# One core, two local layers: SyncE's five transfers of a turn in another order

## The chip, the cores and the metric

The kernel runs on one core of one Trainium2 chip, as one program. The metric is the device time of one execution in microseconds (us). Engines are named as in the profile: PE (matrix products and transposes), PEld (its weight loads), DVE (vector work), ACT (activations and copies), POOL (GpSimd) and SP (SyncE, which here does nothing but issue transfers and wait ahead of them). Each engine works through its own list of instructions strictly in order. All transfers that this text speaks of are issued by SP, so one that waits also holds back every transfer behind it in SP's list.

## The reference

The input is 16 batches of 512 tokens with 128 features. First comes global attention with 16 heads, a residual and a layer norm. Then come two local layers (attention in windows of 64 tokens with the window before, 8 heads, and a gated feed-forward part), again with a residual and a layer norm around both. Cut to what the change touches:

```
x = layernorm(2 * x + attention(x))              # "base" of the last residual
for l in range(2):
    h = shift_token(x)                           # 2nd half of the features comes from the token before
    q, k, v = heads(h @ wqkv[l]);  q, k = rotary(l2norm(q) * qs, l2norm(k) * ks)
    x = x + local_attention(q, k, v) @ wo[l]     # each window sees itself and the one before
    h = shift_token(x);  h = (h - mean) / sqrt(var + 1e-5) * g + b
    a, g = split(h @ w1[l] + b1[l]);  x = x + (a * gelu(g)) @ w2[l] + b2[l]
out = layernorm(base + x)
```

## The kernel before, in words

The program has two stages. `global_attention` takes about 1900 us. `local_layers` takes the rest, and the change lies in it.

**Turns.** The local stage runs 32 batch passes n = 0 to 31, where 0 to 15 are the batches in the first local layer and 16 to 31 the same in the second. It is a software pipeline written out by hand: every engine has a function `step(s, l)`, called a turn here, which calls that engine's pieces for several batches at once. `at(s, k)` is batch s - k, or none where that batch isn't there; `@if_there` then drops the piece. `layer_at(s, k, l)` is that batch's layer. Turns are plain code at the start, around the border of the two layers and at the end, and a loop in between.

**A batch's way, as far as SP is in it:**

- `load_x(n)` (L923, three transfers by `shift_tokens`, L99 to L101) brings batch n from `work` into `x_slot`, with the second half of the features moved down by one token. It waits until PE has taken the batch before it (`xT_ready`), and in the second layer until the first has written the batch (`x_written`). PE's `turn_x(n)` reads the slot in turn n.
- `mix_v(n)` (L935, L936) copies the values `v` to `v_mix`, moved by one window, after ACT's four copies `take_v` (`v_taken`). PE's `weigh_v(n, 0)` waits for it, late in turn n + 1.
- DVE's `add_mid(n)` (L1459, turn n + 3) writes the middle residual `x_mid`. `shift_mid(n)` (L91 to L93, by `shift_halves`) copies it to `h2_in`, which the profile calls `late`, with the second half moved by one token. DVE's `mid_moments(n)` (L1469, L1473, same turn) waits for it; the statistics go to POOL's `deviations`, whose results POOL needs ahead of `to_unit`, which feeds PE's next transposes of q and k, and ACT ahead of `norm_mid`.
- POOL's `add_base(n)` (L1651) adds to `x_mid` what the residual needs: in the first layer a bias, in the second what `load_resid(n)` (L950) has fetched from `resid` in memory. `load_resid(n)` waits until `add_base(n - 1)` has read the one slot (`mid_b_done`). `add_mid(n)` on DVE waits for the same `add_base(n - 1)`.
- `store_out(n)` (L958, second layer only) writes the batch after ACT's `norm_out(n)` (L1319, turn n + 6).

**SP's order before**, in its turn s: `mix_v(s-3)`, `store_out(s-7)`, `shift_mid(s-4)`, `load_resid(s-3)`, `load_x(s)`. SP's turn s runs beside the turn s - 1 of the other engines. Ahead of the first local turn SP loads the small weights, and then waits for two stores of the global stage (`ln_done`, `base_stored`).

Of the kernel before, what the change touches and what calls it, by code (L numbers as in the profile page):

```python
# [19 lines left out]
NB, SEQ = 16, 512  # L20
# [14 lines left out]
LSTEPS = LAYERS * NB  # L35
# [53 lines left out]
def shift_halves(sp, to, source, done):  # L89

    sp.dma_start(to[:, 0, :, :], source[:, 0, :, :]).then_inc(done, 16)  # L91
    sp.dma_start(to[1:P, 1, :, :], source[0:P - 1, 1, :, :]).then_inc(done, 16)
    sp.dma_start(to[0:1, 1, 1:TILES, :], source[P - 1:P, 1, 0:TILES - 1, :]).then_inc(done, 16)  # L93


def shift_tokens(sp, to, source, done):

    half = P // 2
    sp.dma_start(to[:, :, 0:half], source[:, :, 0:half]).then_inc(done, 16)  # L99
    sp.dma_start(to[1:P, :, half:P], source[0:P - 1, :, half:P]).then_inc(done, 16)  # L100
    sp.dma_start(to[0:1, 1:TILES, half:P], source[P - 1:P, 0:TILES - 1, half:P]).then_inc(done, 16)  # L101
# [658 lines left out]
def wait_apart(engine, semaphore, value, passed):  # L760


    engine.wait_ge(semaphore, value)
    engine.sem_inc(passed, 1)
# [19 lines left out]
def at(s, k, end=LSTEPS):  # L784

    if isinstance(s, int):
        return s - k if 0 <= s - k < end else None
    return s - k if k else s


def layer_at(s, k, l):

    return (s - k) >> 4 if isinstance(s, int) else l


def is_first(n):

    return isinstance(n, int) and n == 0
# [25 lines left out]
def local_layers(nc, block, ctx, sems, bank, resid, work, ident, kept, wqkv, wo, w2, b2, out):  # L824
# [8 lines left out]
    def sem(name):  # L833
        return sems.enter_context(nc.semaphore(name))
# [9 lines left out]
    y_taken, ln_done, base_stored = kept["y_taken"], kept["ln_done"], kept["base_stored"]  # L844
# [63 lines left out]
    passed_sp, passed_dve, passed_pool = sem("passed_sp2"), sem("passed_dve2"), sem("passed_pool2")  # L908
# [8 lines left out]
    def seq_tiles(store, n):  # L917
        return store[:, bass.ds((n & (NB - 1)) * TILES, TILES), :]

    @block.sync  # L920
    def _(sp):
        rows = out.rearrange("b (t p) d -> b p t d", p=P)

        @if_there
        def load_x(n):
            if is_first(n):
                return
            wait_apart(sp, x_written, n + 1, passed_sp)
            wait_apart(sp, xT_ready, n, passed_sp)
            shift_tokens(sp, x_slot, seq_tiles(work, n), x_loaded)  # L930

        @if_there
        def mix_v(n):
            wait_apart(sp, v_taken, 4 * n + 4, passed_sp)
            sp.dma_start(v_mix[0:WIN, :, :], v[0:WIN, :, :]).then_inc(v_mixed, 16)  # L935
            sp.dma_start(v_mix[WIN:P, 1:TILES, :], v[WIN:P, 0:TILES - 1, :]).then_inc(v_mixed, 16)  # L936

        @if_there
        def shift_mid(n):
            wait_apart(sp, mid_done, n + 1, passed_sp)  # L940
            if not is_first(n):
                wait_apart(sp, h2_done, n, passed_sp)
            shift_halves(sp, h2_in, x_mid, shifted)

        @if_there
        def load_resid(n, l):
            if l == 0:
                return
            wait_apart(sp, mid_b_done, n, passed_sp)
            sp.dma_start(resid_slot[:, :, :].rearrange("p t d -> p (t d)"),  # L950
                         resid[bass.ds(n - NB, 1)].rearrange("b p c -> p (b c)")).then_inc(resid_loaded, 16)

        @if_there
        def store_out(n, l):
            if l == 0:
                return
            wait_apart(sp, out_done, n - NB + 3, passed_sp)
            sp.dma_start(rows[bass.ds(n - NB, 1)].rearrange("b p t d -> p (b t) d"), out_slot[:, :, :]).then_inc(stored, 16)  # L958

        def load_attention():  # L960
            wait_apart(sp, attn_split, 1, passed_sp)
            sp.dma_start(wqkv_in[:, :], wqkv[1]).then_inc(attn_in, 16)

        def load_small():
            for l in range(LAYERS):
                sp.dma_start(wo_l[:, l, :, :], wo[l].rearrange("(c p) d -> p c d", p=P)).then_inc(out_w, 16)
            for l in range(LAYERS):
                for c in range(3):
                    sp.dma_start(w2_l[0:SIZES[c], l, c, :], w2[l, c * CHUNK:c * CHUNK + SIZES[c], :]).then_inc(down_w, 16)
            sp.dma_start(b2_l[:, :], b2[0].partition_broadcast(P)).then_inc(down_w, 16)  # L970

        def step(s, l):
            mix_v(at(s, 3))
            store_out(at(s, 7), layer_at(s, 7, l))
            shift_mid(at(s, 4))
            load_resid(at(s, 3), layer_at(s, 3, l))
            load_x(at(s, 0))

        wait_apart(sp, y_taken, STEPS, passed_sp)
        load_small()  # L980
        load_attention()
        wait_apart(sp, ln_done, 16 * NB, passed_sp)
        wait_apart(sp, base_stored, 16 * NB, passed_sp)
        step(0, 0)
        for s in range(1, 8):
            step(s, 0)
        with sp.Fori(8, NB) as s:
            step(s, 0)
        for s in range(NB, NB + 8):
            step(s, 1)  # L990
        with sp.Fori(NB + 8, LSTEPS) as s:
            step(s, 1)
        for s in range(LSTEPS, LSTEPS + 7):
            step(s, 1)
        wait_apart(sp, stored, 16 * NB + 16, passed_sp)

# [720 lines left out]
```

## Time and profile before

| | |
|---|---|
| time, median of 3 runs (lowest to highest) | 3375.34 us (3372.43 to 3377.64) |
| the profiled execution: its time / span of the trace | 3376.83 us / 3375.0 us |
| granted clock of PE, mean | 0.974 of full speed |
| PE / PEld / DVE / ACT / POOL busy | 93% / 65% / 69% / 68% / 53% of the span |
| local stage | from about 1881 us to the end |
| a turn of the first local layer, 2234.59 to 2274.76 us | 40.17 us, PE busy 39.19 us |
| a turn of the second local layer, 3195.81 to 3245.03 us | 49.22 us, PE busy 41.21 us |

A busy share is an average over both stages. What a change of the local stage is worth is read from single turns. A row of the timeline gives the start and the length of an instruction, the engine, the line and, in brackets, how long the engine stood idle before it and what ended that. A transfer's row stands under "SPq" and shows how long its issue took, not when the data landed. In the waits, the columns are the waiting engine, its line, whom it waited for, the total in us, how many times, and the longest.

### The profile page before, as it was taken

The page shows a single profiled execution, that of the slowest core. Times are in us where ns is not written, and L with a number is a line of the kernel's source. Part 1 is how long each engine was busy: PE and PEld are TensorE (multiplying, and loading weights), DVE is VectorE, ACT ScalarE, POOL GpSimd, SP SyncE. Part 2 cuts the span into 40 slices and gives each one's busy share as a digit, 9 for nine tenths or more (in the row PEclk, how much of TensorE's full clock was granted, in tenths as well). Part 3 has the DMA queues.
Part 4 walks back from the last instruction along what each step waited for, and adds up shares of the span by engine and source line. Part 5 has one row for each costly group of instructions (what it writes and reads, how often), then busy time and mean ns, then how long its engine had stood idle before and what let it go on. Part 6 is the DMA issues. An engine that isn't in the chain of part 4 may idle for free.

```text
span 3375.0 us, 76018 instructions
## 1 busy us (share of the span) xinstructions
PE 3133.4 (93%) x25688; PEld 2188.5 (65%) x25752; DVE 2340.2 (69%) x4232; ACT 2285.3 (68%) x6196; POOL 1785.7 (53%) x2282
## 2 busy tenths in 40 slices
PE   7999999999999999999999689999999888888886
PEld 4666656656666666666666467777777666666675
DVE  5777767767777777777777567777777676566573
ACT  5666666666666666666666368777777676666674
POOL 2444444434434443444344577777777565566563
PEclk9999999999999999999999899999999999899998
DMA  4000000000000000000000111111111111111111
GB/s 115 5 11 10 1 11 11 4 9 10 11 3 11 11 11 1 11 11 4 4 8 10 44 35 37 35 34 36 35 41 27 42 44 28 44 46 29 42 44 40
DMA packets 95338, 81.54 MB, mean 24 GB/s; under 512 B 47538, under 2 KB 84412, under 8 KB 92988
## 3 DMA queue, kind: packets, MB, share of 16 engines
q1 hardware_dynamic: 95036, 77.80, 9.2%
q8 instruction: 155, 2.54, 0.3%
q14 instruction: 147, 1.20, 0.1%
HBM read 19.08 MB, written 8.39 MB: 8 GB/s over the span
## 4 chain that ended last, share of the span: by engine, by line
PE 69%; DVE 10%; DMA 7%; SPq 6%; issue 5%; POOL 1%; ACT 1%; DVEq 0%; POOLq 0%; ACTq 0%
PE bank L322 15%; PE bank L340 14%; PE bank L313 13%; PE bank L1001 8%; PE bank L262 8%; DMA late<-x_mid 6%; PE bank L350 3%; SPq L101 3%; PE bank L1093 2%; DVE rot_sin L1407 2%; DVE rot L1403 2%; PE bank L1037 1%; PE bank L1045 1%; DVE sumsq L1417 1%; SPq L91 1%
## 5 line engine op out<-in xcount | busy, mean ns | idle before, releaser
L658 POOL TENSOR_SCALAR probs<-probs,rec 128x512 f32<-128x512 f32 x1024 | 696.4, 694 | 971.1 <-DVE rec L449 952.7
L598 ACT ACTIVATE probs<-bank,negmax 128x512 f32<-128x512 f32 x1024 | 692.3, 684 | 320.6 <-DVE negmax L444 299.8
L444 DVE TENSOR_REDUCE negmax<-bank 128x2 f32<-128x1024 f32 x512 | 622.9, 1217 | 368.1 <-PE bank L313 368.1
L322 PEld LDWEIGHTS bank<-ident,probs 128*128 128x128 f32 x4096 | 453.3, 141 | 226.3 <-issue 168.4
L322 PE MATMUL bank<-ident,probs 128*128 128x128 f32 x4096 | 574.4, 278 | 12.0 <-issue 9.4
L340 PE MATMUL bank<-probsT,v 128*64 128x512 f32 x2048 | 497.7, 607 | 0.9 <-DVE late L474 0.9
L313 PE MATMUL bank<-kT,qT 64*128 64x512 f32 x3072 | 464.5, 419 | 1.8 <-DVE kT L439 1.4
L592 ACT ACTIVATE probsT<-bank 128x512 f32<-128x512 f32 x512 | 305.9, 597 | 225.9 <-PE bank L322 225.9
L313 PEld LDWEIGHTS bank<-kT,qT 64*128 64x128 f32 x3072 | 268.0, 186 | 228.6 <-issue 124.4
L1562 POOL TENSOR_TENSOR rot<-rot,rot_sin 128x1024 f32<-128x1024 f32 x128 | 303.8, 2374 | 175.8 <-DVE rot_sin L1407 172.1
L453 DVE COPY probsT<-bank 128x512 f32<-128x512 f32 x512 | 351.2, 686 | 39.2 <-PE bank L322 24.7
L1263 ACT ACTIVATE probs<-bank,negmax 128x128 f32<-128x128 f32 x1024 | 360.0, 383 | 17.2 <-DVE negmax L1434 15.6
L1001 PE MATMUL bank<-wqkv_parts,hT 128*128 128x512 f32 x1152 | 320.0, 414 | 13.8 <-DVE hT L1389 8.2
L1637 POOL TENSOR_TENSOR probs<-probs,rec 128x1024 f32<-128x1024 f32 x128 | 242.8, 1897 | 53.0 <-DVE rec L1440 50.4
L340 PEld LDWEIGHTS bank<-probsT,v 128*64 128x64 f32 x2048 | 125.1, 136 | 215.7 <-issue 215.7
L262 PE MATMUL bank<-x_parts,w_parts 128*128 128x512 f32 x768 | 244.2, 426 | 9.9 <-DVE x_parts L433 7.3
L1001 PEld LDWEIGHTS bank<-wqkv_parts,hT 128*128 128x128 f32 x1152 | 207.6, 193 | 67.3 <-DVE rot_sin L1407 7.4
L1630 POOL TENSOR_TENSOR rot<-rot,rnorm 128x1024 f32<-128x1024 f32 x128 | 241.1, 1915 | 0.5 <-POOLq L1623 0.5
L1263 ACT ACTIVATION_READ_ACCUMULATOR probs<-bank,negmax 128x1 f32 x1024 | 228.7, 223 | 0.0
L1093 PE MATMUL bank<-probsT,v_mix 128*64 128x64 f32 x2048 | 151.0, 248 | 73.0 <-DMA v_mix<-v 66.3
L598 ACT ACTIVATION_READ_ACCUMULATOR probs<-bank,negmax 128x1 f32 x1024 | 206.2, 201 | 0.0
L1407 DVE TENSOR_TENSOR rot_sin<-bank,table 128x256 f32<-128x256 f32 x512 | 190.6, 413 | 0.0
(120 smaller groups left out, 5285.0 us busy)
## 6 DMA issues: line engine op xcount, KB each, us to landing
v_mix<-v SPq DMA_DIRECT2D x32, 512.0 KB, 4.6
v_mix<-v SPq DMA_DIRECT2D x32, 384.0 KB, 6.0
x_slot<-in_L_attn_x SPq DMA_DIRECT2D x16, 256.0 KB, 2.9
work<-in_L_attn_x SPq DMA_DIRECT2D x8, 512.0 KB, 7.3
work<-late SPq DMA_DIRECT2D x16, 256.0 KB, 2.4
resid<-late SPq DMA_DIRECT2D x16, 256.0 KB, 2.1
x_slot<-work SPq DMA_DIRECT2D x32, 128.0 KB
late<-x_mid SPq DMA_DIRECT2D x32, 128.0 KB
```

Source lines behind the costliest of these rows:

```text
L262: last = nc.tensor.matmul(bank[:, PROJ, :], stationary(a), moving(b), start=(j == 0), stop=(j == len(PARTS) - 1))
L313: last = nc.tensor.matmul(bank[:, 2 * (t % 2) + h, :], qT[rows, u, a, t * P:(t + 1) * P], kT[rows, u, b, :], start=(j == 0), stop=(j == le ...
L322: last = nc.tensor.transpose(bank[:, 4 + h, k * P:(k + 1) * P], probs[:, t, h, k * P:(k + 1) * P], ident[:, :])
L340: last = nc.tensor.matmul(bank[DK * h:DK * (h + 1), HEADS_OUT, :], v[:, u, k, at + DK * h:at + DK * (h + 1)], probsT[:, s & 1, h, k, :], s ...
L444: nc.vector.tensor_reduce(negmax[:, t, :], bank[:, 2 * (t % 2):2 * (t % 2) + 2, :], AX_X, ALU.max, negate=True).then_inc(max_ready, 1)
L453: nc.vector.tensor_copy(probsT[:, s & 1, 0, :, t * P:(t + 1) * P], bank[:, 4, :].rearrange("p (k q) -> p k q", q=P)).then_inc(ptA_taken, 1)
L592: nc.scalar.activation(probsT[:, s & 1, 1, :, t * P:(t + 1) * P], bank[:, 5, :].rearrange("p (k q) -> p k q", q=P), ACT.Copy).then_inc(ptB ...
L598: last = nc.scalar.activation(probs[:, t, h, :], bank[:, 2 * (t % 2) + h, :], ACT.Exp, bias=negmax[:, t, h:h + 1], accum_out=sums[:, t, h: ...
L658: nc.gpsimd.tensor_scalar(probs[:, t, h, :], probs[:, t, h, :], rec[:, t, h:h + 1], 1.0, ALU.mult, ALU.mult).then_inc(normed, 1)
L1001: last = nc.tensor.matmul(to, stationary(a), moving(b), start=(j == 0), stop=(j == len(PARTS) - 1))
L1263: last = nc.scalar.activation(probs[:, j % 2, u, :], bank[:, S_AT[j] + h, m * P:(m + 1) * P], ACT.Exp, bias=negmax[:, j % 2, u:u + 1], acc ...
L1562: nc.gpsimd.tensor_tensor(rot[:, t, :], rot[:, t, :], rot_sin[:, t % 2, :], ALU.add).then_inc(rope_added, 1)
```

## The change

SP's turn gets another order, and the two waits ahead of the first local turn go. `mix_v` and `load_x` now stand at its head, `shift_mid` at its end, and the batch numbers of `mix_v`, `store_out` and `shift_mid` go up by one, so that SP's turn s stands beside the other engines' turns s - 1 and s. Since each piece is there for the same batches as before, the number of transfers stays; the plain turns at the start and end become one fewer.

```
         def step(s, l):
-            mix_v(at(s, 3))
-            store_out(at(s, 7), layer_at(s, 7, l))
-            shift_mid(at(s, 4))
+            mix_v(at(s, 2))
+            load_x(at(s, 0))
+            store_out(at(s, 6), layer_at(s, 6, l))
             load_resid(at(s, 3), layer_at(s, 3, l))
-            load_x(at(s, 0))
+            shift_mid(at(s, 3))
...
         load_attention()
-        wait_apart(sp, ln_done, 16 * NB, passed_sp)
-        wait_apart(sp, base_stored, 16 * NB, passed_sp)
         step(0, 0)
-        for s in range(1, 8):
+        for s in range(1, 7):
...
-        for s in range(LSTEPS, LSTEPS + 7):
+        for s in range(LSTEPS, LSTEPS + 6):
```

No instruction of PE, DVE, ACT or POOL is added, taken away or moved. On SP, in a turn of the second local layer, the rows (transfer, what it writes and reads, its shape, the semaphores that it waits for) were these from one `mix_v` to the next:

```order
L935 DMA v_mix<-v 64x2048 [waits v_taken2]
L936 DMA v_mix<-v 64x1536
L958 DMA out<-out_slot 128x4x128 [waits out_done]
L91 DMA late<-x_mid 128x256 [waits mid_done,h2_done]
L92 DMA late<-x_mid 127x256
L93 DMA late<-x_mid 1x16x12
L950 DMA late<-resid 128x512 [waits mid_b_done]
L99 DMA x_slot<-work 128x4x64 [waits x_written,xT_ready]
L100 DMA x_slot<-work 127x4x64
L101 DMA x_slot<-work 1x3x64
```

Now the same stretch of SP's list reads:

```order
L935 DMA v_mix<-v 64x2048 [waits v_taken2]
L936 DMA v_mix<-v 64x1536
L99 DMA x_slot<-work 128x4x64 [waits x_written,xT_ready]
L100 DMA x_slot<-work 127x4x64
L101 DMA x_slot<-work 1x3x64
L958 DMA out<-out_slot 128x4x128 [waits out_done]
L950 DMA late<-resid 128x512 [waits mid_b_done]
L91 DMA late<-x_mid 128x256 [waits mid_done,h2_done]
L92 DMA late<-x_mid 127x256
L93 DMA late<-x_mid 1x16x12
```

Between the shift of one batch's middle residual and the next copy of `v` there stood the residual's load, with its wait for POOL's `mid_b_done`, and the three transfers of a new batch; now nothing stands there. The new batch follows the copy of `v`, and the residual's load comes just ahead of the shift.

At the border of the two stages, SP's list after the last weights was:

```order
L962 DMA wqkv_in<-in_L_ffn_wqkv 128x1536 [waits kept_attn_split]
L99 DMA x_slot<-work 128x4x64 [waits kept_ln_done,kept_base_stored,x_written,xT_ready]
L100 DMA x_slot<-work 127x4x64
L101 DMA x_slot<-work 1x3x64
L99 DMA x_slot<-work 128x4x64 [waits x_written,xT_ready]
L100 DMA x_slot<-work 127x4x64
L101 DMA x_slot<-work 1x3x64
L935 DMA v_mix<-v 64x2048 [waits v_taken2]
```

and is now:

```order
L962 DMA wqkv_in<-in_L_ffn_wqkv 128x1536 [waits kept_attn_split]
L99 DMA x_slot<-work 128x4x64 [waits x_written,xT_ready]
L100 DMA x_slot<-work 127x4x64
L101 DMA x_slot<-work 1x3x64
L935 DMA v_mix<-v 64x2048 [waits v_taken2]
L936 DMA v_mix<-v 64x1536
L99 DMA x_slot<-work 128x4x64 [waits x_written,xT_ready]
L100 DMA x_slot<-work 127x4x64
```

The second batch's load has lost the two waits for the global stage's stores, and the third batch's load now follows the first copy of `v`.

## Rows read from the trace of the kernel before

**Rows 1.** The page's part 4, the chain that ended last, by line.

```profile
PE bank L322 15%; PE bank L340 14%; PE bank L313 13%; PE bank L1001 8%; PE bank L262 8%; DMA late<-x_mid 6%; PE bank L350 3%; SPq L101 3%; PE bank L1093 2%; DVE rot_sin L1407 2%; DVE rot L1403 2%; PE bank L1037 1%; PE bank L1045 1%; DVE sumsq L1417 1%; SPq L91 1%
```

**Rows 2.** Three turns: length, busy PE, PEld, DVE, ACT, POOL (instructions), clock, DMA share, GB/s.

```profile
2234.59:2274.76 40.17, 39.19 (x446) 31.43 (x447) 30.26 (x59) 31.79 (x99) 29.96 (x28) 1.00 0.15 36
3195.81:3245.03 49.22, 41.21 (x446) 33.15 (x447) 31.53 (x67) 33.52 (x103) 30.05 (x29) 0.93 0.17 40
3245.00:3285.00 40.00, 38.99 (x444) 31.27 (x446) 31.51 (x67) 33.39 (x103) 29.99 (x28) 1.00 0.16 43
```

**Rows 3.** Waits of the engines, from 2628 to 3270 us.

```profile
DVE stats L1469 <- DMA late<-x_mid: 118.4, 13, 9.6
...
PE bank L1093 <- DMA v_mix<-v: 66.3, 13, 5.4
```

**Rows 4.** Waits of SP's queue, from 2628 to 3270 us.

```profile
SPq L764 <- POOL work L1651: 422.6, 13, 34.1
```

**Rows 5.** Waits of SP's queue, from 2074 to 2500 us.

```profile
SPq L764 <- DVE x_mid L1459: 120.0, 10, 12.4
```

**Rows 6.** Timeline of SP's queue in one turn of the second local layer.

```profile
3216.95 0.36 SPq L950 DMA_DIRECT2D late<-resid  x1
3217.79 0.71 SPq L99 DMA_DIRECT2D x_slot<-work  x1
...
3219.55 6.41 SPq L101 DMA_DIRECT2D x_slot<-work  x1
3226.27 0.55 SPq L935 DMA_DIRECT2D v_mix<-v  x1
...
3227.58 1.92 SPq L958 DMA_DIRECT2D out<-out_slot  x1
3229.70 2.00 SPq L91 DMA_DIRECT2D late<-x_mid  x1
```

**Rows 7.** The same in the next turn, which has no new batch.

```profile
3266.01 0.37 SPq L950 DMA_DIRECT2D late<-resid  x1
3266.50 0.49 SPq L935 DMA_DIRECT2D v_mix<-v  x1
...
3267.73 1.94 SPq L958 DMA_DIRECT2D out<-out_slot  x1
3271.44 0.62 SPq L91 DMA_DIRECT2D late<-x_mid  x1
```

**Rows 8.** Timeline of DVE: middle residual (L1459) and first moments behind it (L1469).

```profile
2628.08 0.68 DVE L1459 TENSOR_TENSOR x_mid<-bank,work 128x512 f32<-128x512 f32 x1
...
3221.39 0.68 DVE L1459 TENSOR_TENSOR x_mid<-bank,work 128x512 f32<-128x512 f32 x1
...
3240.34 0.87 DVE L1469 BATCH_NORM_STATS2 stats<-late 128x6 f32<-128x128 f32 x4 [9.36 <-DMA late<-x_mid]
...
3270.59 0.68 DVE L1459 TENSOR_TENSOR x_mid<-bank,work 128x512 f32<-128x512 f32 x1
...
3280.55 0.87 DVE L1469 BATCH_NORM_STATS2 stats<-late 128x6 f32<-128x128 f32 x4 [0.41 <-DMA late<-x_mid]
```

**Rows 9.** Timeline of ACT: the last copy of `v` (L1244) and `norm_out` (L1319).

```profile
3251.39 0.58 ACT L1244 ACTIVATE v<-bank 128x512 f32<-128x512 f32 x1
...
3261.41 1.64 ACT L1319 ACTIVATE out_slot<-work,shift,rnorm 128x128 f32<-128x128 f32 x4
```

**Rows 10.** The page's part 6, transfers with KB each and us to landing.

```profile
v_mix<-v SPq DMA_DIRECT2D x32, 384.0 KB, 6.0
```

**Rows 11.** Transfers from 2811 to 2890 us: to landing.

```profile
late<-resid SPq DMA_DIRECT2D x2, 256.0 KB, 2.6
out<-out_slot SPq DMA_DIRECT2D x2, 256.0 KB, 6.0
```

**Rows 12.** Timeline of SP's queue at the border of the two stages.

```profile
1903.90 0.36 SPq L962 DMA_DIRECT2D wqkv_in<-in_L_ffn_wqkv  x1
1904.59 0.71 SPq L99 DMA_DIRECT2D x_slot<-work  x1
```

More of the change, by code:

```diff
@@ L981, in _ @@
         load_attention()
-        wait_apart(sp, ln_done, 16 * NB, passed_sp)
-        wait_apart(sp, base_stored, 16 * NB, passed_sp)
         step(0, 0)
-        for s in range(1, 8):
+        for s in range(1, 7):
             step(s, 0)
-        with sp.Fori(8, NB) as s:
+        with sp.Fori(7, NB) as s:
             step(s, 0)
-        for s in range(NB, NB + 8):
+        for s in range(NB, NB + 7):
             step(s, 1)
-        with sp.Fori(NB + 8, LSTEPS) as s:
+        with sp.Fori(NB + 7, LSTEPS) as s:
             step(s, 1)
-        for s in range(LSTEPS, LSTEPS + 7):
+        for s in range(LSTEPS, LSTEPS + 6):
             step(s, 1)
```

## The prediction

> **What bounds the kernel now.** I read the page's chain first: beside the matrix products, which hold most of it, it names a transfer, `late<-x_mid` with 6%, and an issue on SP's queue, L101 with 3% and L91 with 1% [rows 1]. A queue that issues transfers is on the chain only where somebody waits for what it issues late, so I looked for where that is. The windows of single turns answer it [rows 2]. A turn of the first local layer takes 40.17 us and PE is busy for 39.19 of it: it is almost full. A turn of the second layer takes 49.22 us with the same number of matrix instructions (445 and 446; a record can be missing). PE is busy for 41.21 us there, since its granted clock is 0.93 instead of 1.00: the clock is not steady at the upper level where PE has stood still. So about 8 us of such a turn are idle, and 2 us are slower work behind the idle time.
>
> The waits say on what [rows 3]. Between 2628 and 3270 us, DVE waited 13 times for the shifted middle residual, 118.4 us in all, 9.1 each, and PE 13 times for `v_mix`, 66.3 us, 5.1 each. The two lie beside each other in time and do not add. SP's own waits in this stretch have one cause, POOL's `add_base` (L1651), 13 times, 422.6 us [rows 4]. In the first layer SP instead waits 12.0 us on average (120.0 in 10) for `x_mid` itself, which means that it is early [rows 5].
>
> The timeline of one late turn shows how this comes about [rows 6]. `load_resid` waits for `add_base` until 3216.95. Only then come the new batch (3217.79, of which L101 alone holds the queue for 6.41 us), the copy of `v` at 3226.27, the output at 3227.58, and the shift at 3229.70. But `x_mid` was ready at 3222.07 (3221.39 + 0.68) [rows 8]. So the shift is issued 7.6 us late, and DVE gets it at 3240.34, 18.95 us after it began `x_mid`.
>
> The next turn is the comparison that carries the forecast. It is a turn of the second layer with all its output work, but no new batch is left to load. The residual goes out at 3266.01, the copy of `v` right behind it, and the shift at 3271.44, 0.17 us after `x_mid` [rows 7, 8]. DVE has its data at 3280.55, 9.96 us after it began `x_mid`, having waited 0.41 us for it. The clock is 1.00, and the window of 40.00 us holds 38.99 us of PE's work [rows 2].
>
> **The change part by part.**
>
> *Residual and new batch no longer stand between a shift and the next copy of `v`.* In the second layer this takes away the wait for `add_base`, 0.84 us of residual issue (3216.95 to 3217.79) and 8.48 us of new batch (3217.79 to 3226.27) from ahead of `mix_v` [rows 6]. The copy of `v` then waits for `v` alone. ACT's last copy ends at 3251.97 in the turn with rows [rows 9], 14.5 us before the copy went out at 3266.50 [rows 7]. PE's wait of 5.1 us for `v_mix` is smaller than that by far, so all of it should go.
>
> *The shift is issued when `x_mid` is ready, if SP is through by then.* This is the step that decides. From the end of ACT's last copy of `v` (3251.97) to the end of `x_mid` (3271.27) there are 19.3 us [rows 8, 9]. In them SP now has to issue: the copy of `v`, 1.31 us (3226.27 to 3227.58); the new batch, 8.48; the output, 2.12 (3227.58 to 3229.70); the residual, 0.84. That is 12.75 us [rows 6], which leaves 6.55 to spare. Two waits stand in between. `norm_out` ends at 3263.05 [rows 9]; SP gets to the output at about 3251.97 + 1.31 + 8.48 = 3261.8, so it waits some 1.3 us. The residual's wait for `add_base` was over at 3266.01 [rows 7], 5.3 us before `x_mid`. So the shift is punctual, unless a transfer's issue grows.
>
> It may grow: the new batch is now queued behind the two copies of `v`, and no row shows that pair in this order. From below its cost is nothing. From above it is the whole landing time of the second copy of `v`, 6.0 us [rows 10], less the 1.31 us of issue that have passed, so 4.7 us more and 17.4 in all. The row nearest to it is the shift that follows the copy and the output: L91 took 2.00 us there and 0.62 where it came 4 us after them [rows 6, 7]. I expect some 4 us more on L101, which is hidden.
>
> The Trainium skill bears on why L101, which moves three short pieces, holds the queue so long. "DMA: Bandwidth & Descriptors", section "Why a DMA increments its semaphore by 16 and not by 1", has a copy of 127 partitions run on one engine, where 128 use 16; section "Queues, rings and completion order" has each engine take its pieces in the order of its ring. By these the 127-row copies L100 and L92 each crawl on one engine, and the new batch waits there for `v_mix` to drain first, which speaks against putting it behind. The 6.41 us of L101 behind L100 agree; the sum stays as it is while 17.4 us fit into 19.3.
>
> *What a turn costs then.* From DVE's first moments to its next `x_mid` the late turn took 30.25 us (3240.34 to 3270.59), in which no SP lateness is left; with a punctual shift of 9.96 us that is 40.21 [rows 8]. The first layer's 40.17 says the same from another side [rows 2]. The second layer's additional work (`norm_out` 1.64 us on ACT, the output's moments on DVE) is in both of these halves, and the 0.41 us of wait left shows that it ends at about the time at which the shift lands.
>
> *How many turns.* `x_mid` of batch 16 began at 2628.08, and that of batch 29 at 3270.59: 13 turns, 642.51 us, 49.42 each [rows 8]. The 13 waits of DVE, PE and SP count the same turns [rows 3, 4]. The gain is 13 x (49.42 - 40.21) = 119.7 us. From below it is 13 x 8.99 (18.95 - 9.96) = 116.9; from above, with the 40.00 of the last window, 13 x 9.42 = 122.5.
>
> *The first layer, the border of the layers, and the end.* No gain, no loss: there the shift already goes out on time with 12.0 us to spare [rows 5], and PE doesn't wait for `v_mix`. The new batch comes later than it did, behind the copy of `v`, but PE wants it only in its next turn. What hides this is most of a turn; with that cover gone, its price would be the up to 13.2 us (8.48 + 4.7) of its issue.
>
> *No wait for the stores ahead of the first turn.* SP's last weight was issued by 1904.26 and the second batch from 1904.59 [rows 12]. Both waits and all bookkeeping lie in these 0.33 us, so they were already satisfied, and their removal is worth between 0 and 0.33. I count 0.
>
> **The sum.** 3376.83 of the profiled execution less 119.7 is 3257.1; the median of the runs is 1.5 below the profiled one, so 3256.
>
> **The rivals.**
>
> *A, the queue falls behind again (chance 0.11).* If transfers drain one after the other and each holds the next one back, the copy of `v` counts 6.0 us, the new batch 8.48, the output 6.0 and the residual 2.6 [rows 6, 10, 11]: 23.1 us against 19.3. The shift is then up to 3.8 us late in 13 turns, 49 us in all: 3305, and anything between. For it: L91's 2.00 us behind a full queue. Against it: the turn without a new batch, whose shift landed on time 4.9 us behind `v_mix` and 3.7 behind the output [rows 7].
>
> *B, the wait for `add_base` only moves (0.04).* `load_resid` now stands straight ahead of the shift. If `add_base` ran late, the shift would wait for it and then for the residual's issue and landing, 2.6 us [rows 11]: 34 us, so 3290. Against it: it ended 5.3 us early, and `add_mid` waits for the same semaphore on DVE, so that `x_mid` can't be there before it.
>
> *C, the change doesn't do what it says (0.03).* If the second layer's turns are long by their own work and SP's lateness only fills a gap, nothing moves: 3375. Against it: the turn with that work and without a new batch takes 40.
>
> *D, slower (0.04).* The mechanism is A's in both layers: copy of `v` and new batch now begin only with `v`, instead of before it, so a long enough issue makes the first layer's punctual shift late too. With x the lateness in the second layer, the first has 2.96 less of it (no output, no residual): 13 x (9.2 - x) gained against 15 x (x - 2.96) lost (batches 1 to 15), which turns at x = 5.9, a chain of 25.2 us instead of 12.75. At x = 8 it is 60 us slower than before, 3435. Against it: L101 would have to hold the queue for about three times its 6.41.
>
> **How the numbers follow.** The forecast, 3256, has 0.78; its own range is 3250 to 3263, from the bounds of the gain and some 3 us between runs. About two thirds of A and B lie below 3290. A range of 3249 to 3290 leaves out the rest of A and B, C and D, and some shares of the forecast's own ends: below 2 in 10. Faster by over 0.2% (6.8 us, about what a measurement of this kernel can tell from no change): the forecast, A and B, 0.93. Within it: C, 0.03. Slower: D, 0.04.
>
> **What would show it.** In the second layer: turns of about 40.2 us at a clock of 1.00; the shift's first row within 0.3 us of the end of `x_mid`; DVE's wait for it at 0.4 to 2 us instead of 9; no wait of PE for `v_mix`; SP's waits on `x_mid`, `v` and the output instead of `add_base`. L101 at 6.4 to 11 us, behind `v_mix`. First-layer turns as before, 40.17. The prediction is wrong if L101 runs beyond 13 us (A, then D), if SP still waits for `add_base` with `x_mid` done (B), or if turns stay near 49 with a punctual shift (C).

## The result and the profile after

| | before | after |
|---|---|---|
| time, median of 4 runs (lowest to highest) | 3374.65 us (3372.43 to 3377.64) | 3253.27 us (3250.80 to 3256.86) |
| ratio to before, 95% interval | | 0.9641 (0.9624 to 0.9657) |
| profiled execution: time / span | 3376.83 / 3375.0 us | 3256.86 / 3255.0 us |
| granted clock of PE, mean | 0.974 | 0.988 |

The kernel is 121 us faster; 3256 was forecast. The chain that ended last, by line, in the profile after (the lines behind SP's list have moved up by two: L999 is what L1001 was, L1457 what L1459 was; SP's own keep their numbers):

```profile
PE bank L322 15%; PE bank L340 15%; PE bank L313 13%; PE bank L999 10%; PE bank L262 8%; DMA late<-x_mid 4%; PE bank L350 4%; PE bank L1091 2%; DVE rot_sin L1405 2%; DVE rot L1401 2%; PE bank L1035 2%; PE bank L1043 2%; DVE sumsq L1415 2%; DVE negmax L1432 1%; PE bank L1065 1%
```

Against [rows 1], L101 and L91 of SP's queue are gone from the largest entries, and the shift's transfer is down from 6% to 4%. The windows of a turn of the first and of the second local layer, after (columns as in [rows 2]):

```profile
2236.73:2276.96 40.23, 39.33 (x447) 31.40 (x447) 30.25 (x59) 31.80 (x99) 29.95 (x28) 1.00 0.16 36
3046.03:3086.03 40.00, 39.33 (x448) 31.39 (x447) 31.53 (x67) 33.30 (x103) 30.06 (x29) 1.00 0.21 49
```

The first layer's turn is as it was (40.17). The second layer's fell from 49.22 to 40.00 us, at a clock of 1.00 instead of 0.93. PE's work of a turn takes 39.33 us there instead of 41.21: the two microseconds that the lower clock had cost came back with the idle time. SP's queue in one such turn, from the timeline after:

```profile
3093.07 0.53 SPq L935 DMA_DIRECT2D v_mix<-v  x1
...
3094.69 1.72 SPq L99 DMA_DIRECT2D x_slot<-work  x1
3096.54 0.99 SPq L100 DMA_DIRECT2D x_slot<-work  x1
3097.67 7.33 SPq L101 DMA_DIRECT2D x_slot<-work  x1
3105.41 0.42 SPq L958 DMA_DIRECT2D out<-out_slot  x1
3107.18 0.37 SPq L950 DMA_DIRECT2D late<-resid  x1
3112.43 0.55 SPq L91 DMA_DIRECT2D late<-x_mid  x1
...
3113.74 1.11 SPq L93 DMA_DIRECT2D late<-x_mid  x1
```

and DVE's middle residual (L1457) with the moments behind it (L1467):

```profile
2630.66 0.68 DVE L1457 TENSOR_TENSOR x_mid<-bank,work 128x512 f32<-128x512 f32 x1
...
3111.57 0.68 DVE L1457 TENSOR_TENSOR x_mid<-bank,work 128x512 f32<-128x512 f32 x1
...
3121.33 0.88 DVE L1467 BATCH_NORM_STATS2 stats<-late 128x6 f32<-128x128 f32 x4 [0.16 <-issue]
...
3151.60 0.68 DVE L1457 TENSOR_TENSOR x_mid<-bank,work 128x512 f32<-128x512 f32 x1
```

`x_mid` is ready at 3112.25, and the shift is issued 0.18 us later, not 7.6 us as in [rows 6]. DVE reads its result 9.76 us after it began `x_mid` (18.95 before) and in this turn no longer waits for the transfer. Between 2630 and 3155 us its wait of [rows 3] has shrunk from 118.4 us to 2.4, and PE's wait for `v_mix` is gone from the list. The first line is this wait of DVE, the others are all that SP itself waits for in the same stretch:

```profile
DVE stats L1467 <- DMA late<-x_mid: 2.4, 4, 1.7
SPq L764 <- ACT v L1242: 232.0, 13, 18.8
SPq L764 <- DVE x_mid L1457: 67.2, 14, 4.9
SPq L764 <- POOL work L1649: 14.8, 13, 2.4
SPq L764 <- ACT out_slot L1317: 9.8, 1, 9.8
```

The 422.6 us on `add_base` of [rows 4] have become 14.8. SP now waits for `v` and for `x_mid`, on average 67.2 / 14 = 4.8 us for the latter: it is early, and 4.8 us is what it has to spare.

Where the time came from can be added up. From `x_mid` of batch 16 to that of batch 29, the 13 turns took 520.94 us (2630.66 to 3151.60) instead of 642.51 [rows 8], 121.6 less. Up to batch 16 the execution after was 2.6 us longer (2630.66 against 2628.08), and from batch 29 to the end 1.0 shorter (103.40 against 104.41). Together that is 120.0, the difference of the spans.

### The profile page after: what moved, and what is told of

The parts are those of the page before. It is cut to its first block, busy times and chain, and to the rows that moved or that the text cites. A ratio compares the mean times of both kernels' runs of the same rounds, so it can differ in the third digit from the quotient of the medians.

```text
span 3255.0 us, 76103 instructions
## 1 busy us (share of the span) xinstructions
PE 3106.8 (95%) x25752; PEld 2160.3 (66%) x25752; DVE 2340.1 (72%) x4232; ACT 2283.3 (70%) x6196; POOL 1785.7 (55%) x2282
## 4 chain that ended last, share of the span: by engine, by line
PE 75%; DVE 13%; DMA 4%; issue 4%; ACT 1%; SPq 1%; POOL 1%; DVEq 0%; ACTq 0%; POOLq 0%
PE bank L322 15%; PE bank L340 15%; PE bank L313 13%; PE bank L999 10%; PE bank L262 8%; DMA late<-x_mid 4%; PE bank L350 4%; PE bank L1091 2%; DVE rot_sin L1405 2%; DVE rot L1401 2%; PE bank L1035 2%; PE bank L1043 2%; DVE sumsq L1415 2%; DVE negmax L1432 1%; PE bank L1065 1%
## 5 line engine op out<-in xcount | busy, mean ns | idle before, releaser
L999 PE MATMUL bank<-wqkv_parts,hT 128*128 128x512 f32 x1152 | 318.1, 412 | 13.7 <-DVE hT L1387 8.2
L999 PEld LDWEIGHTS bank<-wqkv_parts,hT 128*128 128x128 f32 x1152 | 206.0, 192 | 67.0 <-DVE rot_sin L1405 7.4
L1234 ACT ACTIVATE squares<-bank 128x512 f32<-128x512 f32 x256 | 147.1, 602 | 60.6 <-PE bank L999 45.8
```

Of the source, the lines that this page charges most:

```text
L999: last = nc.tensor.matmul(to, stationary(a), moving(b), start=(j == 0), stop=(j == len(PARTS) - 1))
```

## The experiments

Theory R says that SP stood on POOL's `add_base` with the shift and all else queued behind it, so moving the residual's load is what counts. Rival N says that the new batch's issue ahead of the copy of `v` was the loss. The first two runs do one half of the change each.

**Only the residual's load ahead of the shift.**

```
-            mix_v(at(s, 2))
             load_x(at(s, 0))
+            mix_v(at(s, 2))
             store_out(at(s, 6), layer_at(s, 6, l))
             load_resid(at(s, 3), layer_at(s, 3, l))
             shift_mid(at(s, 3))
```

> Only the residual's load is moved ahead of the shift; the new batch stays between the shift and the copy of v, as before the change. Theory R (the loss came from SP standing on POOL's add_base, L1649, with the shift and the new batch queued behind it): the whole gain stays, 3253 +- 4 us, second-layer turns of 40.0 us, shift issued within 0.3 us of x_mid, no wait of PE for v_mix although the copy of v goes out 8.5 us later than in the changed kernel. Theory N (the 8.5 us of new batch ahead of the copy of v was the loss): PE still waits up to 5 us for v_mix in each second-layer turn, about 13 x 5 us more than the changed kernel, 3320 us.

Measured: 3252.05 us, ratio 0.9627 (0.9611 to 0.9643): the whole gain. SP's queue in one second-layer turn:

```profile
3090.64 6.36 SPq L101 DMA_DIRECT2D x_slot<-work  x1
3097.22 0.54 SPq L935 DMA_DIRECT2D v_mix<-v  x1
...
3105.58 0.37 SPq L950 DMA_DIRECT2D late<-resid  x1
3110.84 0.51 SPq L91 DMA_DIRECT2D late<-x_mid  x1
```

```profile
3109.99 0.68 DVE L1457 TENSOR_TENSOR x_mid<-bank,work 128x512 f32<-128x512 f32 x1
```

The shift is issued 0.17 us after `x_mid` is ready (3110.67). The new batch goes out as soon as PE has taken the one before, with L101 at 3090.64, so the copy of `v` goes out only at 3097.22; PE doesn't wait for it all the same. N falls.

**Only the new batch behind the copy of `v`.**

```
             store_out(at(s, 6), layer_at(s, 6, l))
-            load_resid(at(s, 3), layer_at(s, 3, l))
-            shift_mid(at(s, 3))
+            shift_mid(at(s, 3))
+            load_resid(at(s, 2), layer_at(s, 2, l))
```

> Only the new batch is moved behind the copy of v; the residual's load stays behind the shift and so waits for add_base ahead of the next copy of v. Theory R: add_base ends some 5.3 us ahead of x_mid, and then the residual 0.84, the copy of v 1.3, the new batch 10.7 and the output about 0.5 us of issue stand ahead of the shift, so it is 7 to 9 us late in the 13 turns, as before: 3350 to 3395 us, with no wait of PE for v_mix. Theory N: the gain is there, 3253 to 3280 us.

Measured: 3393.48 us, ratio 1.0052 (1.0034 to 1.0070), slower than before. SP's queue, and DVE, in one turn:

```profile
3079.10 1.73 SPq L99 DMA_DIRECT2D x_slot<-work  x1
...
3082.82 7.75 SPq L101 DMA_DIRECT2D x_slot<-work  x1
...
3091.75 0.53 SPq L91 DMA_DIRECT2D late<-x_mid  x1
```

```profile
3080.87 0.68 DVE L1457 TENSOR_TENSOR x_mid<-bank,work 128x512 f32<-128x512 f32 x1
...
3100.65 0.87 DVE L1467 BATCH_NORM_STATS2 stats<-late 128x6 f32<-128x128 f32 x4 [10.17 <-DMA late<-x_mid]
```

`x_mid` is ready at 3081.55 and the shift goes out at 3091.75, 10.2 us late; 7 to 9 were expected. DVE gets it 19.78 us after it began `x_mid`. PE no longer waits for `v_mix` and gains nothing by it. So the wait for the shift, not the one for `v_mix`, was what the turn paid, and the new batch's place is worth nothing as long as the residual's load stands where it waits.

**The two waits ahead of the first local turn put back.**

```
         load_attention()
+        wait_apart(sp, ln_done, 16 * NB, passed_sp)
+        wait_apart(sp, base_stored, 16 * NB, passed_sp)
         step(0, 0)
```

> The changed kernel with the two waits for attention's stores put back ahead of the first local turn. Theory: both were met long before, so 0 to 0.3 us, 3253 us, the same as the changed kernel. Rival (the stores' landing held the second batch): 1 us or more slower, and the second batch's first transfer more than 0.5 us after the last weight's issue.

Measured: 3252.16 us, ratio 0.9629 (0.9612 to 0.9645), no difference from the kernel after. The border of the stages, first with the two waits, then in the kernel after:

```profile
1902.17 0.36 SPq L962 DMA_DIRECT2D wqkv_in<-in_L_ffn_wqkv  x1
1902.87 0.71 SPq L99 DMA_DIRECT2D x_slot<-work  x1
```

```profile
1905.82 0.36 SPq L962 DMA_DIRECT2D wqkv_in<-in_L_ffn_wqkv  x1
1906.38 0.71 SPq L99 DMA_DIRECT2D x_slot<-work  x1
```

From the end of the weight's issue to the second batch there are 0.34 us with the waits and 0.20 without: 0.14 us of bookkeeping.

**One more 127-row transfer with each new batch, then two.** The additional transfer stands behind the new batch (two of them in the second run, by `range(2)`) and goes into a tile that nobody reads:

```
             shift_tokens(sp, x_slot, seq_tiles(work, n), x_loaded)
+            for i in range(1):
+                sp.dma_start(x_extra[1:P, :, i * DH:(i + 1) * DH], seq_tiles(work, n)[0:P - 1, :, DH:P]).then_inc(x_loaded, 16)
```

PE's wait for the batch counts the additional ones too.

> The changed kernel with one more 127-row transfer of the new batch (into a tile that nobody reads) behind each new batch: a doubled cost of SP's queue. If SP's issue time is what has to fit ahead of the shift, then with 6.4 to 7.5 us more against 4.8 us of SP's waiting for x_mid in the second layer and 7.2 us in the first, the shift is 1.6 to 2.7 us late in 13 turns and on time in the first layer: 20 to 35 us slower than the changed kernel, 3273 to 3288 us. If the transfers drain beside the queue and SP's time is no limit: 3253 us.

Measured: 3292.36 us, ratio 0.9752 (0.9735 to 0.9768), 39 us more than the kernel after; 20 to 35 were expected. SP's queue in a second-layer turn, and DVE:

```profile
3093.87 0.72 SPq L933 DMA_DIRECT2D x_extra<-work  x1
3094.98 6.74 SPq L961 DMA_DIRECT2D out<-out_slot  x1
...
3102.64 0.54 SPq L91 DMA_DIRECT2D late<-x_mid  x1
```

```profile
3100.18 0.68 DVE L1460 TENSOR_TENSOR x_mid<-bank,work 128x512 f32<-128x512 f32 x1
```

The additional transfer's own issue takes 0.72 us; the output behind it, 0.42 before, now takes 6.74. The shift goes out 1.8 us after `x_mid` (3100.86), as expected. The turns lose what that forecasts: the two profiled executions lie 34.9 us apart, and 28.1 us of this in the 13 turns from batch 16 to batch 29 (549.05 us instead of 520.94), inside the range. Of the other 6.8 us, 4.7 lie ahead of the first `x_mid`; what they come from is not shown. The medians lie further apart, since the profiled execution of the kernel after was the slowest of its four.

> As the run with one more 127-row transfer, with two. One more cost 39 us (3292.4), 1.8 us of lateness in each second-layer turn and nothing on the first layer's shift. Theory (SP's time from the copy of v to x_mid is a hard limit, about 4.8 us of it free in the second layer and 7.2 in the first): 12.8 to 15 us more make the shift 8 to 10 us late in 13 turns and 5.6 to 7.8 in 15: 190 to 250 us on top of the changed kernel, 3440 to 3505 us, slower than the kernel before; this is the point of rival D. If the lateness only grows in the second layer: 3350 to 3390.

Measured: 3586.80 us, ratio 1.0631 (1.0613 to 1.0649). A turn of the *first* layer, where no output stands behind the additional transfers:

```profile
2240.19 7.87 SPq L933 DMA_DIRECT2D x_extra<-work  x2
2248.33 8.11 SPq L91 DMA_DIRECT2D late<-x_mid  x1
```

```profile
2246.61 0.68 DVE L1460 TENSOR_TENSOR x_mid<-bank,work 128x512 f32<-128x512 f32 x1
...
2265.13 0.87 DVE L1470 BATCH_NORM_STATS2 stats<-late 128x6 f32<-128x128 f32 x4 [10.45 <-DMA late<-x_mid]
```

Here the shift's own first transfer holds the queue for 8.11 us. In a turn of the second layer it is the output that does:

```profile
3171.69 7.99 SPq L961 DMA_DIRECT2D out<-out_slot  x1
...
3180.60 1.17 SPq L91 DMA_DIRECT2D late<-x_mid  x1
```

There `x_mid` was ready at 3170.61, so the shift is issued 10.0 us late. Both layers are late: this is the mechanism of rival D, at a price (334 us over the kernel after) above the 190 to 250 expected. Of the 329.5 us between the two spans, 149.9 lie in the second layer's 13 turns, where 104 to 130 were expected, and 166.3 between the first `x_mid` and that of batch 16, where 84 to 117 were. The larger miss is the first layer's: for it SP's time was counted only up to the shift's issue, and not the issue of the shift itself.

**The order of before, with the new batch's 127 rows cut into 112 and 15.**

```
-    sp.dma_start(to[1:P, :, half:P], source[0:P - 1, :, half:P]).then_inc(done, 16)
+    sp.dma_start(to[1:113, :, half:P], source[0:112, :, half:P]).then_inc(done, 16)
+    sp.dma_start(to[113:P, :, half:P], source[112:P - 1, :, half:P]).then_inc(done, 16)
```

> The order of the kernel before, but the new batch's 127-row transfer is cut into 112 and 15 rows. Theory (a 127-row transfer crawls, and the next issue behind it stands for 6.4 us, which was most of the new batch's 8.5): the issue of the new batch falls to about 2.6 us, and with residual 0.84, copy of v 1.3 and output 2.1 the shift is 1.5 us late after add_base instead of 7.6: 13 x about 7.9 us gained, 3273 us, without touching the order. Rival (waiting for add_base itself is the loss, whatever stands behind it): little is gained, over 3340 us.

Measured: 3317.28 us, ratio 0.9829 (0.9812 to 0.9846), between the two. SP's queue in one turn:

```profile
3115.80 0.36 SPq L951 DMA_DIRECT2D late<-resid  x1
3116.62 0.71 SPq L99 DMA_DIRECT2D x_slot<-work  x1
...
3120.68 0.53 SPq L936 DMA_DIRECT2D v_mix<-v  x1
...
3124.21 1.94 SPq L91 DMA_DIRECT2D late<-x_mid  x1
```

```profile
3120.20 0.68 DVE L1460 TENSOR_TENSOR x_mid<-bank,work 128x512 f32<-128x512 f32 x1
```

The new batch takes 4.06 us of SP's time (3116.62 to 3120.68) instead of 8.48; 2.6 were expected. From the residual to the shift there are still 8.41 us, instead of 12.75, so the shift goes out 3.3 us after `x_mid` (3120.88) instead of 7.6. The 13 turns from batch 16 to batch 29 take 594.52 us instead of 642.51: 48.0 us of the 57.7 between the two spans, and 40% of the 121.6 that the new order takes off the same turns. Neither expectation held. The wait costs something because of the issues that stand behind it; shortening one of them brings 40%, and the new order brought the whole.

**The kernel after, with both 127-row transfers cut** (the new batch's as above, the shift's in the same way).

> The changed kernel with the 127-row transfers of new batch and shift cut into 112 and 15 rows. Theory: the shift lands in 2 to 3 us after its issue instead of 8 to 9; DVE's wait of 1.9 us for it in a first-layer turn goes; but the second-layer turns, which don't wait for it any more, take 40.00 us anyway, so the first layer gains 0.2 us a turn: 3250 us, within 0.2% of the changed kernel. If the shift's landing still sets the turn through POOL, a turn falls towards PE's busy 39.3 us: 28 x 0.7 = 20 us, 3233 us.

Measured: 3229.41 us, ratio 0.9576 (0.9556 to 0.9596), 24 us below the kernel after. Here I had expected 3250. The alternative on record, 3233, lies close to what came, but partly by luck: it counted 0.7 us in each of 28 turns, 20 us in all, and the turns gave less. SP's queue (the new batch's 15 rows and the short piece behind them), and DVE in both layers:

```profile
3036.25 0.96 SPq L102 DMA_DIRECT2D x_slot<-work  x1
3037.35 0.80 SPq L103 DMA_DIRECT2D x_slot<-work  x1
```

```profile
2208.36 0.68 DVE L1459 TENSOR_TENSOR x_mid<-bank,work 128x512 f32<-128x512 f32 x1
...
2216.57 0.87 DVE L1469 BATCH_NORM_STATS2 stats<-late 128x6 f32<-128x128 f32 x4
...
2247.98 0.68 DVE L1459 TENSOR_TENSOR x_mid<-bank,work 128x512 f32<-128x512 f32 x1
...
3049.24 0.68 DVE L1459 TENSOR_TENSOR x_mid<-bank,work 128x512 f32<-128x512 f32 x1
...
3089.14 0.68 DVE L1459 TENSOR_TENSOR x_mid<-bank,work 128x512 f32<-128x512 f32 x1
```

A first-layer turn takes 39.62 us instead of 40.2, and DVE has its moments 8.2 us after `x_mid` without a wait; a second-layer turn 39.90 instead of 40.0. The two spans lie 26.4 us apart: 10.4 us of this between the `x_mid` of batch 0 and that of batch 16, 2.1 in the next 13 turns, 3.8 from the `x_mid` of batch 29 to the end, and 10.1 ahead of the first `x_mid`. Of these last, 4.5 us were there before the load of batch 0 was issued (1833.50 instead of 1838.04), in the global stage, where the edit changes nothing; the run with the two waits put back had that load at 1833.94 as well. The others are about what PE's wait for the second batch at the border lost, which was 12.41 us in the kernel after and is 6.60 here:

```profile
1919.18 1.09 PE L1007 MATMUL bank<-ident,x_slot 128*128 128x128 f32 x4 [12.41 <-DMA x_slot<-work]
```

**In addition the second batch ahead of the small weights.**

```
+        for s in range(2):
+            step(s, 0)
         load_small()
         load_attention()
-        step(0, 0)
-        for s in range(1, 7):
+        for s in range(2, 7):
```

> The kernel with both transfers cut, and in addition the second batch issued ahead of the small weights at the border of the stages (it stood behind 8.9 us of their issue, and PE waited 12.4 us for it). Theory: PE has other work until 1906.8 of the changed kernel's trace and POOL gives it q and k from 1917 on, so of the 12.4 us some 4 to 7 come back: 3243 to 3247 us. If PE's wait there is covered by POOL's work anyway: 3250 us, no gain.

Measured: 3232.68 us, ratio 0.9581 (0.9564 to 0.9597), no gain over the run before. PE at the border, in the run before:

```profile
1908.67 1.09 PE L1009 MATMUL bank<-ident,x_slot 128*128 128x128 f32 x4 [6.60 <-DMA x_slot<-work]
```

and with it:

```profile
1904.29 0.66 PE L1010 MATMUL bank<-ident,x_slot 128*128 128x128 f32 x4 [0.30 <-DVE rot_sin L1408]
...
1914.67 1.08 PE L1046 MATMUL bank<-ident,rot 128*128 128x128 f32 x4 [7.28 <-POOL rot L1631]
```

The 6.60 us of waiting for the batch are gone, and soon after PE waits 7.28 us for POOL instead. The two versions can't be told apart by their times.

## Why the prediction was right, and where its steps were off

- **The bound.** That the second layer's turns were long because SP's queue ran late, and not by their own work, is shown by the kernel after (40.00 us with the same work) and by the run with the residual's load alone. The row read as 445 matrix instructions says 446 [rows 2], which changes nothing.
- **The size.** 13 turns x 9.21 = 119.7 was forecast and 13 x 9.35 = 121.6 came: a turn went to 40.07 and not to 40.21. Both halves came out: 9.76 us from `x_mid` to the moments for 9.96, and 30.23 (3081.34 to 3111.57) for 30.25 from there to the next `x_mid`. The one turn that had no new batch left to load gave the first of them.
- **Which half of the change does it.** The first step took residual and new batch away from ahead of the copy of `v` together, and counted PE's 5.1 us for `v_mix` as a loss that goes. It does go, but it is worth nothing by itself: with the new batch alone moved the wait for `v_mix` is gone and the kernel is slower than before. The residual's load alone brings the gain. The step named two causes where one did it. The turn without a new batch could not tell them apart: its shift was on time because 8.48 us of issue were missing, with the residual's load still at its old place. That the price was right all the same comes from what it is a price of, a punctual shift, whatever makes it punctual.
- **The new batch behind the copy of `v`.** "Some 4 us more on L101" missed in size and place: L99 takes 1.72 us instead of 0.71, L100 0.99 instead of 0.77, and L101 7.33 instead of 6.41. From L99's start to L101's end there are 10.31 us (3094.69 to 3105.00) instead of 8.17 (3217.79 to 3225.96), 2.1 more. It is hidden, as forecast.
- **SP's waits in between.** SP was to wait 1.3 us for the output. In the turns with a new batch it doesn't, as that batch's issue covers the wait; the one wait of 9.8 us falls in the turn that has no new batch. It waits 1.1 us (14.8 in 13) for `add_base`, and then has 4.8 us to spare, between the forecast's 6.55 without any growth and 1.9 with all of it.
- **DVE's wait of 0.4 to 2 us for the shift** is hardly there in the second layer: 2.4 us in all, in 4 turns, the longest 1.7. In the turn shown DVE stood idle for 0.16 us and not for the transfer. In the first layer DVE's wait is the same, as forecast (18.4 us in 10 before, 19.1 in 10 after, from 2080 to 2500 us); what SP has to spare there fell from 12.0 us to 7.25 (72.5 in 10).
- **The two waits at the border**: between 0 and 0.33 us was the bound, 0.14 is what the two timelines show.
- **The rivals.** A and B would have left a late shift: it is on time. C falls with the 40.00 us. D's mechanism exists, as the run with two more transfers shows, but there the queue was held for some 15 us longer (7.87 for the two, and 7.6 more for what stands behind them).

The Trainium skill, "DMA: Bandwidth & Descriptors", sections "Why a DMA increments its semaphore by 16 and not by 1" and "Queues, rings and completion order", spoke against the new batch's new place: 127 rows on one engine, behind the copies of `v` in its ring. The runs fit the first half as far as they go: cut into 112 and 15 rows, the batch's last piece is issued in 0.80 us instead of 7.33. But behind the shift's 127 rows L93 is issued in 1.11 us, and no run shows which engine a transfer ran on. The second half fits the 2.1 us above, too little to reach the shift.

## What to carry to other kernels

In an in-order queue, first look for the instruction that waits for something late, and ask what behind it was ready long ago: here one load with a wait, put ahead of a transfer that had to be punctual instead of behind it, was worth 3.6%, while all other moves of the same change were worth nothing. A turn in the trace that happens to lack one piece of the work (here the last one, without a new batch) is a free experiment; its time priced the change to within 2 us, though it could not say which move would bring it. And a wait that vanishes is worth only what isn't covered: PE's 5.1 us for `v_mix` and its 6.6 us for the second batch both went without a gain.

## What the runs showed of the hardware that I had not expected

The price of the new batch's 127-row transfer is paid by the issue of the transfer behind it. The additional one, of the same shape, was issued in 0.72 us, and the output behind it then took 6.74 instead of 0.42; with two, the shift's first transfer took 8.11 instead of 0.53. The line that is slow in the timeline is thus not the one to mend. Not every 127-row transfer does this: behind the shift's (L92, 127x256), L93 is issued in 1.11 us. Both carry 127 KB, the shift's in one piece of 256 elements a row and the new batch's in four of 64; no run varies this alone, so why one holds the queue and the other doesn't stays open. Cutting the new batch's 127 rows into 112 and 15 costs one more issue of about 1 us and takes 6.5 us off the next one (7.33 to 0.80); the issue of the whole batch falls from 10.31 us to 5.81 (3032.34 to 3038.15). The shift, cut in the same way, lands early enough that DVE, which waited 1.9 us for it in a first-layer turn, doesn't wait at all.
